# Queries and keys as two fp16 halves: attention scores as three half products in a fused 16-sequence kernel

## The chip, the cores and the metric

The program runs on one core of a Trainium2 chip. A core has a matrix engine (PE, with its weight loads shown apart as PEld), a vector engine (DVE), a scalar engine (ACT), GpSimd (POOL) and a sync engine that issues transfers (SP). The metric is the device time of one execution in microseconds (us). Matmul operands come from SBUF, the results land in PSUM; the kernel uses the eight PSUM banks as five rotating working banks `W`, one bank `L` and two banks `Cb`.

## The reference

Sixteen sequences of 375 tokens and 128 channels pass through five layers: a token mixer with a softmax over 31 taps followed by a 31-tap convolution to 512 channels, SELU and a projection back (345 tokens remain); an attention with 8 heads of width 64; a small mixture of 8 experts; a linear attention; and a routed mixture of 64 experts. The change is in the first attention:

```
xn = layernorm(h) * gamma + beta
q, k, v = split(xn @ w_qkv.T + b_qkv)
content   = einsum(q + u_bias, k)
pos_score = einsum(q + v_bias, pos)
attn = softmax((content + pos_score) * 64 ** -0.5)
out  = einsum(attn, v) @ w_out.T + b_out
```

The kernel puts `q + u` and `q + v` of a head on top of each other in 128 partitions, and the head's keys and positions likewise, so that one product with 128 contracted rows gives content and position score together.

## The kernel before, in words

The main part is a software pipeline over the 16 sequences ("batches", `every_batch`). One `iteration` runs the attention of batch b (role `a`), the 8-expert layer of batch b-1 (`f`), the linear attention and the routing of batch b-2 (`l`), parts of the token mixer of batches b+4 and b+5 (`tm`, `tl`), and a share of the convolution, which is done for a pair of batches over two iterations. The same order is written out once for each engine. Nothing is scheduled at run time: each engine goes through its own list, in order, and waits on semaphores.

An iteration has three parts. The **head** turns the normalised rows of b and adds the attention output of b-1. The **projection stage** has 15 points `r`, in the order of `PROJ`: q0 k0 q1 q2 k1 q3 q4 k2 q5 q6 k3 q7 v0 v1 v2. At each point PE does a projection as three fp16 products (`mm3`) into a `W` bank; PE, ACT and DVE add what hangs on other tables: `MIX_AT` puts the token mixer's transposes on points 1, 4, 7, 11 (ACT copies them out as `bandT`) and the products that use `bandT` on points 2, 5, 9, 13 (ACT copies them to `y`); `FULL.ln2 = 6` is where PE turns the normalised rows of b-1 (DVE makes them at point 4, copies the turned rows out at point 7 as `xT` and splits them into `mx_hl`); `FULL.gate = 9` is where PE computes the gate logits from `xT` (DVE takes them at point 10, ACT makes their exponential at point 12); `tok_logits` follows the last point and needs the last `y`. Each point also has a few convolution products. The **step stage** has 28 steps. For each of the 24 units (head, third of the queries) PE makes the scores `S` (a 115 x 345 tile), DVE takes the negated row maximum (`nmax`), ACT the exponential (`Pm`), one step later PE turns it (`T`) and ACT copies it to `PT`; expert products `hid` and `Y` of b-1, the products with V, and convolution products stand between. After the pipeline, 64 experts run in a stage of their own.

The queries leave PSUM by one ACT instruction per head (line 1471), the keys by two DVE instructions per pair of heads (lines 1966 and 1967), since the two heads of a pair go to different partitions. A bank is free for its next use when the signal in `FREED` comes. `every_batch` is preceded by a setup that splits weights (`weights_low`) and places the positions beside the keys (`copy_positions`).

Of the kernel before, what the change touches and what calls it, by code (L numbers as in the profile page):

```python
# [8 lines left out]
F16 = mybir.dt.float16  # L9
# [10 lines left out]
A = TOK // J  # L20
# [16 lines left out]
WS = 16.0  # L37
ALPHA = 1.6732632423543772848170429916717
# [236 lines left out]
FREED |= {("k", g): ("k_ready", g + 1, 0) for g in range(H0 // 2)}  # L275
# [53 lines left out]
def build(nc, dram, out, per):  # L329
# [19 lines left out]
    with ctx:  # L349
# [88 lines left out]
        Q = qv[:, 0:H0 * TOK].rearrange("p (h t) -> p h t", h=H0)  # L438
# [4 lines left out]
        KP = area_k[:, 0:H0 * TOK].rearrange("p (h t) -> p h t", h=H0)  # L443
# [70 lines left out]
        s_posu = ctx.enter_context(nc.semaphore("setup_pos_used"))  # L514
        s_setup = ctx.enter_context(nc.semaphore("setup_done"))
# [486 lines left out]
        def _(pe):  # L1002
# [235 lines left out]
            def iteration(ro):  # L1238
# [36 lines left out]
                for s in range(STEPS):  # L1275
                    if ro.a is not None and s < UNITS:
                        h, j = s // J, s % J
                        step(ro, ("S", s), lambda w: mm(w[0:A, 0:TOK], Q[:, h, j * A:(j + 1) * A], KP[:, h, :]))
                    late(ro.l, ro.order.late.get(s), ro.tl)
                    if ro.a is not None and 1 <= s <= UNITS:  # L1280
                        pe.wait_ge(p_ready.h, p_ready.at(ro.a, s))
                        step(ro, ("T", s - 1), lambda w: turn_p(w, s - 1))
                    if ro.f is not None and s in ro.order.hid:
                        hidden(ro, ro.order.hid[s])
                    if ro.parity == 1 and ro.pair is not None and s == W2_STEP:
                        for r in range(2):
                            tok_out(ro.pair, r)
                    conv_at(ro, STEP0 + s)
                    if ro.a is not None and pair_at(s, 2) is not None:
                        attend_pair(ro, pair_at(s, 2))  # L1290
                    if ro.f is not None and s in ro.order.down:
                        down(ro, ro.order.down[s])
# [36 lines left out]
            pe.wait_ge(s_posu, H0 // 2)  # L1329
# [48 lines left out]
        def _(act):  # L1378
# [86 lines left out]
            def iteration(ro):  # L1465
                for at in range(FRONT):
                    conv_at(ro, at)
                for r, (name, h) in enumerate(PROJ):
                    if ro.a is not None and name == "q":
                        bank = wait_full(act, ro, ("q", h))  # L1470
                        act.activation(Q[:, h, :], bank[:, 0:TOK], ACT.Identity, bias=q_b[:, h:h + 1],  # L1471
                                       scale=DH ** -0.5 / WS).then_inc(q_ready.h, 1)
                    if ro.a is not None and name == "v":
                        bank = wait_full(act, ro, ("v", h))
                        act.activation(V[:, h, :], bank[0:A, :], ACT.Copy).then_inc(v_ready.h, 1)
                    if ro.tm is not None and r in MIX_AT:
                        tok_band(ro.tm, MIX_AT[r])
                    late(ro.l, ro.order.late.get(r - len(PROJ)))
                    if ro.f is not None and r == ro.order.gate + 3:
                        act.wait_ge(gexp_in.h, gexp_in.at(ro.f, 1))  # L1480
                        act.activation(gl[:, :], gl[:, :], ACT.Exp).then_inc(gexp_out.h, 1)
                    conv_at(ro, FRONT + r)
# [43 lines left out]
            def round_weights():  # L1526
                act.wait_ge(s_split, 16 * 6)
                act.activation(w_hl[:, 0, 0:WIDE].rearrange("p (h r d) -> p h r d", h=H0, r=2), q_twice, ACT.Copy, scale=WS)
                act.activation(w_hl[:, 0, WIDE:], w_stage[:, H0 * DH:], ACT.Copy, scale=WS).then_inc(s_whi, 1)

            def copy_positions(g):

                act.wait_ge(s_pos, g + 1)
                act.wait_ge(s_lo, NPROD * (OC - 1) + 5)
                act.activation(KP[0:DH, 2 * g + 1, :], W[g][0:DH, 0:TOK], ACT.Copy)
                act.activation(KP[DH:, 2 * g, :], W[g][DH:, 0:TOK], ACT.Copy).then_inc(s_posu, 1)

# [66 lines left out]
        def _(dve):  # L1604
# [333 lines left out]
            def iteration(ro):  # L1938
# [24 lines left out]
                for r, (name, n) in enumerate(PROJ):  # L1963
                    if ro.a is not None and name == "k":
                        bank = wait_full(dve, ro, ("k", n))
                        dve.tensor_scalar(KP[0:DH, 2 * n, :], bank[0:DH, 0:TOK], 1 / WS, k_b[0:DH, n:n + 1], ALU.mult, ALU.add)
                        dve.tensor_scalar(KP[DH:, 2 * n + 1, :], bank[DH:, 0:TOK], 1 / WS, k_b[DH:, n:n + 1],  # L1967
                                          ALU.mult, ALU.add).then_inc(k_ready.h, 1)
# [67 lines left out]
            def weights_low():  # L2036
                dve.wait_ge(s_whi, 1)
                q_halves = w_hl[:, :, 0:WIDE].rearrange("p x (h r d) -> p x h r d", h=H0, r=2)
                for copy in range(2):
                    dve.scalar_tensor_tensor(q_halves[:, 1, :, copy, :], q_twice[:, :, copy, :], WS,  # L2040
                                             q_halves[:, 0, :, copy, :], ALU.mult, ALU.subtract)
                dve.scalar_tensor_tensor(w_hl[:, 1, WIDE:], w_stage[:, H0 * DH:], WS, w_hl[:, 0, WIDE:],
                                         ALU.mult, ALU.subtract).then_inc(s_setup, 1)

            def biases():
# [4 lines left out]
                done(dve.tensor_scalar(q_b[:, :], q_b[:, :], DH ** -0.5, None, ALU.mult))  # L2050
# [17 lines left out]
            for i in range(LAG, CHUNKS + LAG + 2):  # L2068
# [148 lines left out]
```

## Time and profile before

| | us |
|---|---|
| median of 3 runs | 2408.83 |
| lowest, highest | 2405.95, 2411.47 |
| the profiled execution | 2405.53 |
| its span, first to last instruction | 2403.8 |
| PE busy | 1994.7 (83%) |
| DVE busy | 1468.8 (61%) |
| ACT busy | 857.2 (36%) |
| POOL busy | 812.4 (34%) |

Setup takes the first 200 us, the pipeline runs to about 2000 us, the rest is the expert stage. An iteration takes 110 to 130 us, of which the projection stage takes 18. Busy time of PE includes the latency of pipelined products, so the pace of products is read from the starts of successive ones. A wait is shown in brackets behind the instruction that was late, with the engine whose work ended it.

### The profile page before, as it was taken

To read this page: it belongs to the slowest core of one execution; us is meant where nothing else is said; L and a number is where in the kernel's file an instruction comes from. 1 tells how busy PE (TensorE), PEld (TensorE's weight loads), DVE (VectorE), ACT (ScalarE), POOL (GpSimd) and SP (SyncE) were. 2 spreads that over 40 slices of the span, in tenths; PEclk is the share of its full clock that TensorE was granted. 3 is DMA by queue.
4 is the path that set the end of the run, shared out by engine and by line. 5 is a ranking of instruction groups with operands and counts; after the bars stand their busy time and mean duration, and the time that the engine had idled before them with its cause. 6 is when DMAs were issued, how large, how long until landed. Compare 5 with 4: busy or idle time off the path is not lost. (4 is left out here: it accounts for less than half of the span.)

```text
span 2403.8 us, 48851 instructions
## 1 busy us (share of the span) xinstructions
PE 1994.7 (83%) x16960; PEld 1596.6 (66%) x16960; DVE 1468.8 (61%) x4358; ACT 857.2 (36%) x2169; POOL 812.4 (34%) x641
## 2 busy tenths in 40 slices
PE   3578998999999989998999899999997787346660
PEld 2577877887787778777877788777875555224430
DVE  4785365676767666766676767676756757524440
ACT  2353453434344424342434344434333342012110
POOL 3340000023233213221423223131505143768885
PEclk9989999999999989998999999999999998667775
DMA  6674743444244323432333234132300000037765
GB/s 198 204 268 157 255 164 122 156 125 124 76 125 132 95 70 111 128 100 61 112 119 99 77 92 132 65 93 74 112 1 10 6 4 20 11 79 130 117 95 71
DMA packets 167611, 251.75 MB, mean 105 GB/s; under 512 B 67380, under 2 KB 123012, under 8 KB 166609
## 3 DMA queue, kind: packets, MB, share of 16 engines
q10 hardware_dynamic: 43672, 153.59, 19.4%
q0 software_dynamic: 56688, 51.20, 10.0%
q1 hardware_dynamic: 67016, 43.91, 7.0%
q8 instruction: 138, 2.26, 0.4%
q14 instruction: 97, 0.79, 0.1%
HBM read 203.09 MB, written 87.40 MB: 121 GB/s over the span
## 5 line engine op out<-in xcount | busy, mean ns | idle before, releaser
L1004 PE MATMUL Cb<-seq_hi,ring 128*128 128x174 f16 x4544 | 599.1, 241 | 29.8 <-DVE seq_lo L1672 20.7
L1004 PE MATMUL Cb<-seq_lo,ring 128*128 128x174 f16 x2272 | 530.9, 241 | 0.0
L920 POOL DMA_INDIRECT slots_dram<-rows,slot_i x384 | 459.0, 1195 | 119.9 <-issue 119.9
L908 POOL TENSOR_TENSOR rstd<-ve,minus_half 115x3 f32<-115x3 f32 x64 | 70.4, 1101 | 1144.5 <-DVE ve L1736 655.6
L1004 PEld LDWEIGHTS Cb<-seq_hi,ring 128*128 128x128 f16 x4544 | 406.2, 98 | 60.2 <-DVE seq_lo L1672 21.2
L1004 PE MATMUL W<-area_k,qv 128*115 128x345 f32 (+1 forms) x1536 | 432.6, 480 | 13.3 <-DVE h L1923 8.8
L1496 ACT ACTIVATE area_h<-W,nmax 115x345 f32<-115x345 f32 x384 | 210.2, 547 | 651.6 <-DVE nmax L1988 633.7
L1988 DVE TENSOR_REDUCE nmax<-W 115x1 f32<-115x345 f32 x384 | 196.8, 513 | 271.0 <-PE W L1004 236.8
L1177 PEld LDWEIGHTS W<-ident,area_h 115*115 115x115 f32 x1152 | 166.4, 182 | 114.1 <-ACT area_h L1496 40.2
L1004 PEld LDWEIGHTS Cb<-seq_lo,ring 128*128 128x128 f16 x2272 | 222.8, 98 | 17.4 <-issue 0.2
L1907 DVE SCALAR_TENSOR_TENSOR area_h<-area_h,W 128x345 f32<-128x345 f32 x256 | 131.4, 514 | 142.6 <-ACT area_h L1463 118.1
L1004 PEld LDWEIGHTS W<-area_k,qv 128*115 128x115 f32 (+1 forms) x1536 | 163.5, 163 | 82.2 <-issue 21.6
L1004 PE MATMUL W<-w2eT,area_h 128*115 128x128 f32 x1536 | 200.7, 282 | 19.8 <-DVE area_h L1907 12.8
L1004 PE MATMUL W<-mx_hl,w_hl 128*128 128x345 f16 x960 | 193.3, 317 | 26.9 <-DVE area_h L2014 22.3
L1177 PE MATMUL W<-ident,area_h 115*115 115x115 f32 x1152 | 187.3, 272 | 32.8 <-ACT area_h L1496 24.8
L1004 PEld LDWEIGHTS W<-w2eT,area_h 128*115 128x115 f32 x1536 | 182.2, 184 | 30.9 <-DVE area_h L1907 16.2
L1502 ACT ACTIVATE area_k<-W 115x345 f32<-115x345 f32 x384 | 173.0, 450 | 7.0 <-PE W L1177 6.5
L1471 ACT ACTIVATE qv<-W,q_b 128x345 f32<-128x345 f32 x128 | 69.9, 549 | 201.7 <-PE W L1004 201.6
L1463 ACT ACTIVATE area_h<-W 128x345 f32<-128x345 f32 x288 | 132.2, 459 | 21.6 <-DVE area_h L1907 13.5
L1004 PEld LDWEIGHTS W<-mx_hl,w_hl 128*128 128x128 f16 x960 | 94.1, 101 | 53.9 <-DVE area_h L2014 25.0
L1004 PE MATMUL W<-x_hl,w_hl 128*128 128x345 f16 x576 | 114.2, 311 | 1.6 <-DVE area_k L1967 1.6
L1923 DVE SCALAR_TENSOR_TENSOR h<-W,comb,h 115x128 f32<-115x128 f32 x384 | 110.3, 343 | 4.9 <-PE L L1004 0.5
(233 smaller groups left out, 2930.7 us busy)
## 6 DMA issues: line engine op xcount, KB each, us to landing
ring<-filters_dram ACTq DMA_DIRECT2D x252, 512.0 KB, 4.0
filters_dram<-ring ACTq DMA_DIRECT2D x36, 512.0 KB, 4.8
slots_dram<-in_empty_slots POOLq DMA_DIRECT2D x8, 1544.0 KB, 14.0
area_k<-slots_dram SPq DMA_DIRECT2D x64, 193.0 KB
band<-band_dram SPq DMA_DIRECT2D x64, 189.0 KB, 4.3
slots_dram<-rows,slot_i POOLq DMA_INDIRECT x384
x_win<-in_xpad SPq DMA_DIRECT2D x16, 252.0 KB
qv<-in_wc POOLq DMA_DIRECT2D x2, 1984.0 KB, 10.4
```

Of the source, the lines that this page charges most:

```text
L908: pool.tensor_tensor(rstd[g][:, :], ve[g][:, :], minus_half[:, :], ALU.pow)\
L920: pool.indirect_dma_start(out=slots_d, out_offset=bass.IndirectOffsetOnAxis(ap=slot_i[parity(b)][:, m:m + 1], axis=0), in_=rows[parity(b)] ...
L1004: return pe.matmul(o, l, r, start=start, stop=stop)
L1177: last = pe.transpose(w[0:A, i * A:(i + 1) * A], Pm[:, u % 2, i * A:(i + 1) * A], ident[0:A, 0:A])
L1463: act.activation(th[:, n % 2, :], bank[:, 0:TOK], ACT.Tanh, scale=0.5 / WS).then_inc(th_ready.h, 1)
L1471: act.activation(Q[:, h, :], bank[:, 0:TOK], ACT.Identity, bias=q_b[:, h:h + 1], scale=DH ** -0.5 / WS).then_inc(q_ready.h, 1)
L1496: act.activation(Pm[:, s % 2, :], bank[0:A, 0:TOK], ACT.Exp, bias=nmax[:, s % 2:s % 2 + 1], accum_out=psums[:, s // J, s % J:s % J + 1]).t ...
L1502: act.activation(pt_of(u), bank[0:A, 0:TOK].rearrange("p (i a) -> p i a", i=J), ACT.Copy)\
L1907: dve.scalar_tensor_tensor(dst, th[:, n % 2, :], 1.0, bank[:, 0:TOK], ALU.add, ALU.mult)\
L1923: ins = dve.scalar_tensor_tensor(dst[:, s], bank[0:A, s], scale, h1[:, s], ALU.mult, ALU.add)
L1988: dve.tensor_reduce(nmax[:, s % 2:s % 2 + 1], bank[0:A, 0:TOK], AX.X, ALU.max, negate=True).then_inc(nmax_ready.h, 1)
```

## The change

Scale factors are chosen so that a query bank already holds the scaled query: its weights get the factor `QS` = 4, the keys and positions are divided by `K_DOWN` = 32. In the space of one fp32 tile each, `Q_hl` and `KP_hl` hold the fp16 rounding of the values (index 0) and the fp16 rest (index 1).

- PE: a unit's scores are high x high, high x low and low x high (`mm3`, already used by the projections) and no longer one fp32 product.
- Queries: ACT writes the rounding, DVE the rest from the same bank; the bank is free after DVE.
- Keys: ACT writes the biased keys as fp32 to `th` (also the scratch of the 8-expert layer's tanh), waits for that instruction, and writes both heads' roundings; DVE then subtracts. The bank is free after ACT's first instruction.
- Setup: DVE gets `positions_low`, eight instructions behind `weights_low`, and PE waits for it before the pipeline.

```diff
-FREED |= {("k", g): ("k_ready", g + 1, 0) for g in range(H0 // 2)}
+FREED |= {("k", g): ("k_biased", g + 1, 0) for g in range(H0 // 2)}
...
@@ tensor engine @@
-                        step(ro, ("S", s), lambda w: mm(w[0:A, 0:TOK], Q[:, h, j * A:(j + 1) * A], KP[:, h, :]))
+                        step(ro, ("S", s), lambda w: mm3(w[0:A, 0:TOK], [Q_hl[:, i, h, j * A:(j + 1) * A] for i in range(2)],
+                                                         [KP_hl[:, i, h, :] for i in range(2)]))
...
-            pe.wait_ge(s_posu, H0 // 2)
+            pe.wait_ge(s_poslo, H0 // 2)
@@ scalar engine @@
-                        act.activation(Q[:, h, :], bank[:, 0:TOK], ACT.Identity, bias=q_b[:, h:h + 1],
-                                       scale=DH ** -0.5 / WS).then_inc(q_ready.h, 1)
+                        act.activation(Q_hl[:, 0, h, :], bank[:, 0:TOK], ACT.Identity, bias=q_b[:, h:h + 1])\
+                            .then_inc(q_hi.h, 1)
+                    if ro.a is not None and name == "k":
+
+                        bank = wait_full(act, ro, ("k", h))
+                        if h >= 2:
+                            act.wait_ge(k_ready.h, k_ready.at(ro.a, h - 1))
+                        elif ro.kind == "full" and ro.before == "full":
+                            act.wait_ge(hid_ready.h, hid_ready.at(back(ro.f, 1), NHID))
+                        act.activation(th[:, h % 2, :], bank[:, 0:TOK], ACT.Identity, bias=k_b[:, h:h + 1],
+                                       scale=1 / (K_DOWN * WS)).then_inc(k_biased.h, 1)
+                        act.wait_ge(k_biased.h, k_biased.at(ro.a, h + 1))
+                        act.activation(KP_hl[0:DH, 0, 2 * h, :], th[0:DH, h % 2, :], ACT.Copy)
+                        act.activation(KP_hl[DH:, 0, 2 * h + 1, :], th[DH:, h % 2, :], ACT.Copy).then_inc(k_hi.h, 1)
@@ vector engine @@
+                    if ro.a is not None and name == "q":
+                        bank = wait_full(dve, ro, ("q", n))
+                        dve.wait_ge(q_hi.h, q_hi.at(ro.a, n + 1))
+                        dve.scalar_tensor_tensor(Q_hl[:, 1, n, :], bank[:, 0:TOK], q_b[:, n:n + 1], Q_hl[:, 0, n, :],
+                                                 ALU.add, ALU.subtract).then_inc(q_ready.h, 1)
                     if ro.a is not None and name == "k":
-                        bank = wait_full(dve, ro, ("k", n))
-                        dve.tensor_scalar(KP[0:DH, 2 * n, :], bank[0:DH, 0:TOK], 1 / WS, k_b[0:DH, n:n + 1], ALU.mult, ALU.add)
-                        dve.tensor_scalar(KP[DH:, 2 * n + 1, :], bank[DH:, 0:TOK], 1 / WS, k_b[DH:, n:n + 1],
-                                          ALU.mult, ALU.add).then_inc(k_ready.h, 1)
+                        dve.wait_ge(k_hi.h, k_hi.at(ro.a, n + 1))
+                        for half, h in (slice(0, DH), 2 * n), (slice(DH, 2 * DH), 2 * n + 1):
+                            ins = dve.tensor_tensor(KP_hl[half, 1, h, :], th[half, n % 2, :], KP_hl[half, 0, h, :], ALU.subtract)
+                        ins.then_inc(k_ready.h, 1)
...
+            def positions_low(g):
+                dve.wait_ge(s_posu, g + 1)
+                for half, h in (slice(0, DH), 2 * g + 1), (slice(DH, 2 * DH), 2 * g):
+                    ins = dve.scalar_tensor_tensor(KP_hl[half, 1, h, :], W[g][half, 0:TOK], 1 / K_DOWN, KP_hl[half, 0, h, :],
+                                                   ALU.mult, ALU.subtract)
+                ins.then_inc(s_poslo, 1)
...
-                done(dve.tensor_scalar(q_b[:, :], q_b[:, :], DH ** -0.5, None, ALU.mult))
+                done(dve.tensor_scalar(q_b[:, :], q_b[:, :], QS, None, ALU.mult))
+                done(dve.tensor_scalar(k_b[:, :], k_b[:, :], 1 / K_DOWN, None, ALU.mult))
...
                     weights_low()
+                    for g in range(H0 // 2):
+                        positions_low(g)
```

How the order on the engines changes is shown at two places of the projection stage. First ACT, points 0 to 5 (`qv` holds queries, `area_k` keys, `area_h` contains `th`). Before:

```order
L1471 ACTIVATE qv<-W,q_b 128x345
L1390 ACTIVATE bandT<-L 126x384
L1471 ACTIVATE qv<-W,q_b 128x345
L1395 ACTIVATE y<-L,tok_bias 128x96
L1471 ACTIVATE qv<-W,q_b 128x345
L1390 ACTIVATE bandT<-L 126x384
```

And now:

```order
L1479 ACTIVATE qv<-W,q_b 128x345
L1488 ACTIVATE area_h<-W,k_b 128x345
L1491 ACTIVATE area_k<-area_h 64x345
L1492 ACTIVATE area_k<-area_h 64x345
L1398 ACTIVATE bandT<-L 126x384
L1479 ACTIVATE qv<-W,q_b 128x345
L1403 ACTIVATE y<-L,tok_bias 128x96
L1479 ACTIVATE qv<-W,q_b 128x345
L1488 ACTIVATE area_h<-W,k_b 128x345
L1491 ACTIVATE area_k<-area_h 64x345
L1492 ACTIVATE area_k<-area_h 64x345
L1398 ACTIVATE bandT<-L 126x384
```

Three instructions for a pair's keys now stand ahead of `bandT` at points 1 and 4 (and 7). The second place is DVE, points 1 to 7 (`xh` are the normalised rows of b-1, `xT` the turned ones). Before:

```order
L1966 TENSOR_SCALAR area_k<-W,k_b 64x345
L1967 TENSOR_SCALAR area_k<-W,k_b 64x345
L1966 TENSOR_SCALAR area_k<-W,k_b 64x345
L1967 TENSOR_SCALAR area_k<-W,k_b 64x345
L1746 TENSOR_SCALAR xh<-h,mv,rstd 115x128 x3
L1966 TENSOR_SCALAR area_k<-W,k_b 64x345
L1967 TENSOR_SCALAR area_k<-W,k_b 64x345
L1974 COPY xT<-W 128x345
```

And now, from point 0:

```order
L1987 SCALAR_TENSOR_TENSOR qv<-W,q_b,qv 128x345
L1992 TENSOR_TENSOR area_k<-area_h,area_k 64x345 x2
L1987 SCALAR_TENSOR_TENSOR qv<-W,q_b,qv 128x345 x2
L1992 TENSOR_TENSOR area_k<-area_h,area_k 64x345 x2
L1766 TENSOR_SCALAR xh<-h,mv,rstd 115x128 x3
L1987 SCALAR_TENSOR_TENSOR qv<-W,q_b,qv 128x345 x2
L1992 TENSOR_TENSOR area_k<-area_h,area_k 64x345 x2
L1999 COPY xT<-W 128x345
```

The query rests are new, and `xh` and `xT` still stand behind the keys of points 4 and 7, whose two instructions now read what ACT wrote and not the bank.

## Rows read from the trace of the kernel before

**Rows 1.** The page's 40 slices of 60 us: granted clock of PE, tenths

```profile
PEclk9989999999999989998999999999999998667775
```

**Rows 2.** Windows: a projection stage, its step stage, the next step stage

```profile
core 0: us, PE busy (x) PEld busy (x) DVE busy (x) ACT busy (x) POOL busy (x), PEclk, DMA share, GB/s
1243.00:1260.00 17.00, 17.00 (x175) 13.25 (x173) 12.03 (x43) 8.96 (x20) 13.26 (x12) 1.00 0.47 138
1260.00:1362.00 102.00, 92.81 (x819) 76.06 (x818) 70.21 (x209) 39.42 (x105) 21.53 (x18) 1.00 0.27 82
1380.00:1482.00 102.00, 100.38 (x943) 83.87 (x942) 70.89 (x217) 41.76 (x113) 25.28 (x23) 1.00 0.36 108
```

**Rows 3.** Timeline of PE in one step: start us, length us, instruction

```profile
1204.83 0.77 PE L1004 MATMUL W<-area_k,qv 128*115 128x345 f32 x2
1205.43 0.47 PE L1177 MATMUL W<-ident,area_h 115*115 115x115 f32 x3
1205.73 0.61 PE L1004 MATMUL W<-mx_hl,w_hl 128*128 128x345 f16 x3
1206.18 0.24 PE L1004 MATMUL Cb<-seq_lo,ring 128*128 128x174 f16 x1
```

**Rows 4.** Waits of PE from 440 to 1880 us: total, times, longest

```profile
PE W L1004 <- DVE area_h L2014: 17.8, 12, 2.2
PE W L1177 <- ACT area_h L1496: 15.2, 16, 2.1
```

**Rows 5.** Weight loads, shapes apart: count, busy us, mean ns, idle before

```profile
L1004 PEld LDWEIGHTS W<-mx_hl,w_hl 128*128 128x128 f16 x960 | 94.1, 101 | 53.9 <-DVE area_h L2014 25.0 <-DVE area_h L1913 4.0 <-DVE h L1923 1.5
L1004 PEld LDWEIGHTS W<-w_hl,x_hl 128*115 128x115 f16 x144 | 16.5, 131 | 4.9 <-DVE gl L1883 0.4
```

**Rows 6.** ACT and DVE instructions, shapes apart: count, busy us, mean ns

```profile
L1471 ACT ACTIVATE qv<-W,q_b 128x345 f32<-128x345 f32 x128 | 69.9, 549 | 201.7 <-PE W L1004 201.6
L1536 ACT ACTIVATE area_k<-W 64x345 f32<-64x345 f32 x4 | 1.8, 454 | 0.0
L1752 DVE TENSOR_TENSOR mx_hl<-xT,mx_hl 128x345 f16<-128x345 f32 x16 | 8.3, 519 | 0.5
```

**Rows 7.** Timeline of a projection stage, its points 1 to 9, all engines

```profile
1242.95 0.60 PE L1004 MATMUL W<-x_hl,w_hl 128*128 128x345 f16 x3
...
1244.82 0.37 PE L1004 MATMUL L<-bandT,x_win 126*32 126x96 f32 x8
...
1246.41 0.60 PE L1004 MATMUL W<-x_hl,w_hl 128*128 128x345 f16 x3
...
1247.49 0.49 ACT L1390 ACTIVATE bandT<-L 126x384 f32<-126x384 f32 x1 [0.79 <-PE L L1032]
...
1248.13 0.37 PE L1004 MATMUL L<-bandT,x_win 126*32 126x96 f32 x8
1248.25 0.86 DVE L1746 TENSOR_SCALAR xh<-h,mv,rstd 115x128 f32<-115x128 f32 x3
1249.27 0.48 PE L1164 MATMUL W<-ident,xh 115*128 115x115 f32 x3
1249.97 0.60 PE L1004 MATMUL W<-x_hl,w_hl 128*128 128x345 f16 x3
...
1251.82 0.52 DVE L1974 COPY xT<-W 128x345 f32<-128x345 f32 x1
...
1252.46 0.77 PE L1004 MATMUL W<-gate0T,xT 128*115 128x8 f32 x6
```

**Rows 8.** The same stage, its end: last `y`, then the logits on PE

```profile
1258.29 0.33 ACT L1395 ACTIVATE y<-L,tok_bias 128x96 f32<-128x96 f32 x1
...
1259.28 1.02 PE L1004 MATMUL L<-wlT,x_T 128*96 128x124 f32 x8
```

**Rows 9.** End of setup: DVE, then PE's wait for it

```profile
185.66 0.77 DVE L1700 TENSOR_TENSOR conv_s<-Cb,conv_s 128x348 f32<-128x348 f32 x1
...
191.12 7.34 PE L1004 MATMUL Cb<-w2T,selu 128*115 128x128 f32 x48 [5.05 <-DVE selu L1681]
```

More of the change, by code:

```diff
@@ L37 @@
 WS = 16.0
+QS = 4.0
+K_DOWN = QS * DH ** 0.5
 ALPHA = 1.6732632423543772848170429916717
@@ L437, in build @@
         qv = sb("qv", [128, H0 * TOK + J * H0 * DH])
-        Q = qv[:, 0:H0 * TOK].rearrange("p (h t) -> p h t", h=H0)
+        Q_hl = qv[:, 0:H0 * TOK].bitcast(F16).rearrange("p (x h t) -> p x h t", x=2, h=H0)
         V = qv[0:A, H0 * TOK:].rearrange("p (j n) -> p j n", j=J)
@@ L442, in build @@
         area_k = sb("area_k", [128, H0 * TOK + 3 * J * TOK])
-        KP = area_k[:, 0:H0 * TOK].rearrange("p (h t) -> p h t", h=H0)
+        KP_hl = area_k[:, 0:H0 * TOK].bitcast(F16).rearrange("p (x h t) -> p x h t", x=2, h=H0)
         PT = area_k[0:A, H0 * TOK:].rearrange("p (r j t) -> p r j t", r=3, j=J)
@@ L514, in build @@
         s_posu = ctx.enter_context(nc.semaphore("setup_pos_used"))
+        s_poslo = ctx.enter_context(nc.semaphore("setup_pos_low_ready"))
         s_setup = ctx.enter_context(nc.semaphore("setup_done"))
@@ L541, in build @@
         mx_split = Signal("mix_x_split")
+        q_hi = Signal("q_hi_ready", H0)
         q_ready = Signal("q_ready", H0)
+        k_biased = Signal("k_biased", H0 // 2)
+        k_hi = Signal("k_hi_ready", H0 // 2)
         k_ready = Signal("k_ready", H0 // 2)
@@ L1527, in round_weights @@
                 act.wait_ge(s_split, 16 * 6)
-                act.activation(w_hl[:, 0, 0:WIDE].rearrange("p (h r d) -> p h r d", h=H0, r=2), q_twice, ACT.Copy, scale=WS)
+                act.activation(w_hl[:, 0, 0:WIDE].rearrange("p (h r d) -> p h r d", h=H0, r=2), q_twice, ACT.Copy, scale=QS)
                 act.activation(w_hl[:, 0, WIDE:], w_stage[:, H0 * DH:], ACT.Copy, scale=WS).then_inc(s_whi, 1)
@@ L1534, in copy_positions @@
                 act.wait_ge(s_lo, NPROD * (OC - 1) + 5)
-                act.activation(KP[0:DH, 2 * g + 1, :], W[g][0:DH, 0:TOK], ACT.Copy)
-                act.activation(KP[DH:, 2 * g, :], W[g][DH:, 0:TOK], ACT.Copy).then_inc(s_posu, 1)
+                act.activation(KP_hl[0:DH, 0, 2 * g + 1, :], W[g][0:DH, 0:TOK], ACT.Copy, scale=1 / K_DOWN)
+                act.activation(KP_hl[DH:, 0, 2 * g, :], W[g][DH:, 0:TOK], ACT.Copy, scale=1 / K_DOWN).then_inc(s_posu, 1)
             tok_exp(0)
@@ L2039, in weights_low @@
                 for copy in range(2):
-                    dve.scalar_tensor_tensor(q_halves[:, 1, :, copy, :], q_twice[:, :, copy, :], WS,
+                    dve.scalar_tensor_tensor(q_halves[:, 1, :, copy, :], q_twice[:, :, copy, :], QS,
                                              q_halves[:, 0, :, copy, :], ALU.mult, ALU.subtract)
```

## The prediction

> **What bounds the kernel now.** I read four views, in this order. The page first: PE is busy 83% of the span, DVE 61%, ACT 36%, and the expert stage at the end, where the granted clock falls [rows 1], has no part in the change. Then the windows of one iteration. In a projection stage PE is busy all 17 of 17 us at the full clock (2.4 GHz), while DVE has 12.0 and ACT 9.0 us of work; in the two step stages that follow a pair it is busy 92.8 and 100.4 of 102 us [rows 2]. So PE sets the pace nearly everywhere, and a PE instruction that gets shorter shortens the kernel, unless it stands where PE was waiting anyway. Third, the timeline of one step, which gives the pace of products by the distance of their starts [rows 3]. Last, the timeline of a projection stage, to see how much earlier than needed each thing arrives that PE asks ACT and DVE for [rows 7, 8]. That view decides the forecast: these margins are 0.1 to 0.7 us. PE is at 17 of 17 not because others are far ahead, but because they are just in time.
>
> **Scores on PE: what is removed.** A unit's fp32 product is two passes in the records; it starts at 1204.83 and the next group at 1205.43, so 0.60 us. Three fp16 products over the same 345 columns take from 1205.73 to 1206.18, so 0.45 us [rows 3]. The gain is 0.15 us per unit, with 24 x 16 = 384 units 57.6 us. Not all of it is on the path. Where PE waits, what it did between the source of the late result and the wait is in that wait's shadow. In two step stages PE is idle 9.2 + 1.6 = 10.8 us [rows 2], a wait lasts (17.8 + 15.2) / (12 + 16) = 1.2 us [rows 4], so there are about 9 waits in 48 units. With one score product in the shadow of each, 39 of 48 count: -46.8 us, the value I take. The ends are -57.6 (none in a shadow) and -36 (two for each wait). A fp16 product with 115 weight columns and 345 moving ones does not occur before, so its pace is bounded by neighbours: 0.15 us for 345 columns with 128 weight columns [rows 3], and below that nothing; weight loads of 115 fp16 columns take 131 ns against 101 ns for 128 [rows 5], still under the 150 ns of a product, so I leave 0.45.
>
> **Keys in the projection stage: the wait that is added.** Today DVE takes both heads' keys from the bank. The bank of k1 is full at 1246.41 + 0.60 = 1247.01 and DVE starts the next thing in its list, `xh`, at 1248.25: 1.24 us [rows 7]. Now the chain is ACT with bias (0.55, as the queries' instruction), ACT's own wait, two ACT copies of 64 x 345 (0.45 each), then two DVE subtractions (0.52 each, as the nearest fp16 rest) [rows 6], with four handovers; each of these I put at 0.05 us, between nothing and the 0.12 us that pass between the end of `xT`'s copy at 1252.34 and the product that needs it at 1252.46 [rows 7]. Sum: 0.55 + 0.90 + 1.04 + 0.20 = 2.69 us, 1.45 us more than today. The copies read SBUF, where the row's instruction reads PSUM; their bounds are 0.3 (by width, if the fixed part went) and 0.55 us. DVE and ACT are in order, so everything behind the keys in both lists comes later, and PE stops at it:
>
> - Point 2, `bandT` behind k0's three ACT instructions. k0 is full at 1243.55, ACT is through at +1.55 = 1245.10, `bandT` takes 0.49, a handover 0.05: 1245.64. PE wants it at 1244.82 [rows 7]. Stall 0.8 us.
> - Points 5 and 6, behind k1. `bandT` at 1247.01 + 1.55 + 0.54 = 1249.10, wanted at 1248.13: 1.0. Then `xh`, 1.45 later than 1249.11, wanted at 1249.27, a margin of 0.16 [rows 7]: 1.3 in all, in which the 1.0 is contained.
> - Point 9, the gate logits, behind k2 and `xT`: 1.45 less the margin of 0.12 [rows 7]: 1.3 us.
> - After point 14, `tok_logits` waits for the last `y`. k3 delays DVE's gate work, this ACT's exponential, this the last `y`. Margin 1259.28 - 1258.62 = 0.66 [rows 8]: 0.8 us.
>
> Iterations 1 to 11 have the first three (3.4 us each, 37.4 us), 1 to 10 the last (8.0 us); iteration 0 has no gate work and pays 0.8 + 1.0 = 1.8 us; iterations 12 to 15 have no token mixer and pay twice 1.3 (10.4 us). Together +57.6 us. Bounds: half of it, 29 us, if copies and handovers come out near their lower ends (the chain then adds some 0.8 us and the margins take their part), and 75 us if each stall is 0.3 us longer because `th` costs more or the SELU instructions of the convolution, which ACT also has in this stage of every other iteration, fall in between.
>
> A rule of the Trainium skill bears on the copies ("VectorE: DVE Perf Modes", section on the TRN2 errata for SBUF sources): an ACT instruction that reads SBUF has a fixed part of 224 cycles and not of 172. By it each copy is 0.04 us longer than the row from PSUM [rows 6], a pair of heads 0.09 us, and the sum about 4 us higher. The row has no SBUF source, so I keep its value.
>
> **Query rests.** Eight DVE instructions of about 0.52 us [rows 6] per batch are 4.2 us in a stage where DVE has 5 idle us [rows 2]; the keys save it 0.1. They cost nothing by themselves: the rest of q0 falls where DVE waited for k0, those of q1 and q2 before k1, and a query's bank has at least four other banks' turns before it comes again. If that cover were gone, each would cost up to 0.4 us, 50 us in all; the stalls above stretch the stage and make it wider. The first scores need all rests; the last is made behind the gate work, some 0.7 us early.
>
> **Setup.** `positions_low` puts 8 x 0.52 = 4.2 us between the weights' rests and the convolution sums at 185.66, and PE waits 5.05 us for what follows from these [rows 9]: +4.2 us, between 3.3 and 4.7.
>
> **Sum.** The profiled execution took 2405.53 us, 1.7 more than its span. -46.8 + 57.6 + 4.2 = +15.0 gives 2420.5 us. The median of the runs shown is 3.3 us above the profiled one, so I say 2424 us.
>
> **Rivals.**
>
> 1. The gain wins. The added chain is cheap (copies at 0.3 us, handovers hidden), the stalls are 29 us or less: 2408.8 - 46.8 + 29 + 4 = 2395 us; with everything at its good end, 2384. For it: the instruction lengths are latencies, and ACT and DVE overlap the ends of instructions without a wait between. Against it: ACT waits for itself between bias and copies, and the two copies and the two subtractions start in different partition halves, as the two instructions for the keys did that take the whole 1.24 us today [rows 7].
> 2. PE's clock falls. The new stalls of around 1 us stand four in 18 us. The profile grants 2.4 GHz in most slices, a little less in some of the pipeline, and clearly less in the expert stage, where PE waits much [rows 1]. If each iteration got one stretch at 1.2 GHz that costs it 2 us more, 15 of them are 30 us: 2454 us. Against it: in the window with 9.2 idle us the clock is 1.00 throughout [rows 2].
> 3. Three products are no cheaper than hoped. If the 30 ns by which a 115-column fp16 load is longer [rows 5] shows in each of three products, a unit gains 0.06 us, 18.7 us in all, and the time is 2408.8 - 18.7 + 57.6 + 4.2 = 2452 us. Against it: one load runs beside one product, and 131 is below 150 ns. The Trainium skill ("TensorE: Matmul & The Clock Gate", section on weight-path perf modes) says that the fast weight load is on only with 128 weights and a type other than fp32; the trace agrees, with its 131 against 101 ns. That rule takes the fast load from the new scores.
> 4. The effects cancel, within the noise: stalls of 40 us with the gain taken, 2406 us.
>
> **How the numbers follow.** Chances: my forecast 0.50, rival 1 0.22, rival 2 0.12, rival 3 0.06, rival 4 0.10. The likeliest case by itself is 2410 to 2440 us. The range that leaves 2 in 10 outside goes from rival 1 to rival 2: 2394 to 2454. Below 2404 us (faster by over 0.2%, about what a measurement of this kernel can tell) lies rival 1 with its worse end cut off: 0.22. Within 0.2%: rival 4 and the low edge of the forecast: 0.13. Slower: 0.65.
>
> **What would show it.** The first two products of a unit's scores start 0.15 us apart, and the next group 0.45 us after the first; if that is 0.54, rival 3 holds. A projection stage, from the first query product to the first scores, grows from 18.0 to about 22 us, with waits of PE for `bandT`, `xh`, `xT` and `y` of 0.8 to 1.4 us; if it stays under 20, the chain was overpriced and rival 1 holds. A step stage gets 2.5 to 3.5 us shorter. More of the slices at 8 or below would mean rival 2. The setup's wait for SELU grows from 5.05 to about 9.2 us. I am wrong if `bandT` and `xT` arrive in time, or if DVE, with the rests added, comes late to the first row maximum.

## The result, and the profile after

| | us |
|---|---|
| median before, 8 runs on the same chip | 2407.48 (2402.32 to 2415.05) |
| median after, 8 runs | 2449.59 (2443.84 to 2452.14) |
| ratio of the times, 95% interval | 1.0171 [1.0155, 1.0187] |
| predicted | 2424, range 2394 to 2454 |

The kernel became slower, as forecast, and the time lies in the range, though above the 2410 to 2440 us that I had called the likeliest case. The change costs 41 us where 15 were forecast, almost three times as much. The first lines of the page after: busy time of each engine, then the shares of PE in 40 slices and the granted clock in tenths.

```profile
span 2446.6 us, 50202 instructions
...
PE 1967.7 (80%) x17344; PEld 1623.8 (66%) x17344; DVE 1528.9 (62%) x4495; ACT 953.4 (39%) x2361; POOL 816.1 (33%) x641
...
PE   3577998999898979897999899989997887437660
...
PEclk9988999999999999998999999999999998768675
```

PE is busy 27 us less than before and the span is 43 us longer: some 70 us of new waits. The waits of PE in the changed kernel between 210 and 2000 us (total, times, longest) say where they are:

```profile
PE W L1184 <- ACT area_h L1516: 27.5, 40, 1.8
PE L L1011 <- ACT bandT L1398: 24.5, 25, 1.7
...
PE W L1011 <- DVE xT L1999: 20.1, 14, 2.1
...
PE W L1171 <- DVE xh L1766: 15.3, 15, 3.1
...
PE W L1011 <- DVE qv L1987: 5.0, 6, 1.4
```

`bandT`, `xT` and `xh` are the three that the prediction named. `area_h L1516` is the exponential of a step (`Pm`), which PE awaits before it can turn it; in the same stretch of the kernel before, it came 27 times with 24.8 us in all (the line stands under "Scores alone"), so it grew by 2.7 us only.

To see which part of the span grew, I cut each trace at the first query product, the first score product and the next first query product of every iteration. The lengths (us) are differences of starts in the timelines. "Projection" is from the first query product to the first scores, "step" the rest of an iteration, and the last iteration's step part goes up to the expert stage.

| | starts at | projection, it. 0 | 1 to 11 | 12, 13 | 14, 15 | step, 0 to 13 | step, 14, 15 | experts | span |
|---|---|---|---|---|---|---|---|---|---|
| before | 203.2 | 19.0 | 195.7 | 29.9 | 23.9 | 1367.4 | 296.1 | 268.5 | 2403.8 |
| after | 211.6 | 21.3 | 254.5 | 38.8 | 37.5 | 1331.4 | 282.8 | 268.8 | 2446.6 |
| difference | +8.4 | +2.3 | +58.8 | +8.9 | +13.7 | -36.0 | -13.4 | +0.3 | +42.8 |

A projection stage of iteration 9 in detail (start, length, instruction, and in brackets the idle time before it with what ended it). It starts at 1270.95 and its first scores at 1294.05; the stage before took 18.0 us [rows 2, 7, 8].

```profile
1274.56 0.37 PE L1011 MATMUL L<-bandT,x_win 126*32 126x96 f32 x8 [0.84 <-ACT bandT L1398]
...
1276.15 0.60 PE L1011 MATMUL W<-x_hl,w_hl 128*128 128x345 f16 x3
...
1276.79 0.55 ACT L1488 ACTIVATE area_h<-W,k_b 128x345 f32<-128x345 f32 x1 [0.35 <-PE W L1011]
...
1277.37 0.49 ACT L1491 ACTIVATE area_k<-area_h 64x345 f16<-64x345 f32 x1
...
1277.88 0.49 ACT L1492 ACTIVATE area_k<-area_h 64x345 f16<-64x345 f32 x1
1278.39 0.49 ACT L1398 ACTIVATE bandT<-L 126x384 f32<-126x384 f32 x1
1278.40 1.04 DVE L1992 TENSOR_TENSOR area_k<-area_h,area_k 64x345 f16<-64x345 f32 x2 [1.34 <-ACT area_k L1492]
...
1278.93 0.37 PE L1011 MATMUL L<-bandT,x_win 126*32 126x96 f32 x8 [0.99 <-ACT bandT L1398]
...
1279.47 1.06 DVE L1766 TENSOR_SCALAR xh<-h,mv,rstd 115x128 f32<-115x128 f32 x3
...
1280.66 0.51 PE L1171 MATMUL W<-ident,xh 115*128 115x115 f32 x3 [0.43 <-DVE xh L1766]
...
1284.71 0.52 DVE L1999 COPY xT<-W 128x345 f32<-128x345 f32 x1
...
1285.36 0.77 PE L1011 MATMUL W<-gate0T,xT 128*115 128x8 f32 x6 [1.43 <-DVE xT L1999]
...
1292.67 0.33 ACT L1403 ACTIVATE y<-L,tok_bias 128x96 f32<-128x96 f32 x1
...
1293.13 1.08 PE L1011 MATMUL L<-wlT,x_T 128*96 128x124 f32 x8 [0.80 <-ACT y L1403]
...
1294.05 0.60 PE L1011 MATMUL W<-area_k,qv 128*115 128x345 f16 x3
```

The chain of the keys can be read off: bank of k1 full at 1276.75, bias, two copies, two subtractions, `xh` at 1279.47. Behind it PE stands for `bandT`, `xh`, `xT` and `y`, all four.

And two steps of the scores on PE, in the same iteration:

```profile
1298.95 0.60 PE L1011 MATMUL W<-area_k,qv 128*115 128x345 f16 x3
1299.38 0.47 PE L1184 MATMUL W<-ident,area_h 115*115 115x115 f32 x3
...
1301.58 0.60 PE L1011 MATMUL W<-area_k,qv 128*115 128x345 f16 x3
1302.71 0.55 PE L1184 MATMUL W<-ident,area_h 115*115 115x115 f32 x3 [0.54 <-ACT area_h L1516]
```

The first unit shows the gain: the next group starts 0.43 us after the scores, not 0.60 as before [rows 3]. The second shows where a part of it goes: PE is through early and waits 0.54 us for the exponential.

### The profile page after: what moved, and what is told of

The parts are those of the page before. It is cut to its first block and busy times, and to the rows that moved or that the text cites. A ratio compares the mean times of both kernels' runs of the same rounds, so it can differ in the third digit from the quotient of the medians.

```text
span 2446.6 us, 50202 instructions
## 1 busy us (share of the span) xinstructions
PE 1967.7 (80%) x17344; PEld 1623.8 (66%) x17344; DVE 1528.9 (62%) x4495; ACT 953.4 (39%) x2361; POOL 816.1 (33%) x641
## 5 line engine op out<-in xcount | busy, mean ns | idle before, releaser
L1011 PEld LDWEIGHTS Cb<-seq_hi,ring 128*128 128x128 f16 x4544 | 407.9, 98 | 61.4 <-DVE seq_lo L1692 21.3
L1516 ACT ACTIVATE area_h<-W,nmax 115x345 f32<-115x345 f32 x384 | 210.1, 547 | 605.7 <-DVE nmax L2013 588.9
L1011 PE MATMUL W<-area_k,qv 128*115 128x345 f16 (+1 forms) x1920 | 375.0, 389 | 17.1 <-DVE h L1943 8.8
L1011 PEld LDWEIGHTS W<-area_k,qv 128*115 128x115 f16 (+1 forms) x1920 | 189.8, 139 | 95.4 <-issue 24.5
L1011 PE MATMUL W<-mx_hl,w_hl 128*128 128x345 f16 x960 | 195.3, 320 | 29.4 <-DVE area_h L2039 23.9
L1184 PEld LDWEIGHTS W<-ident,area_h 115*115 115x115 f32 x1152 | 160.4, 183 | 71.2 <-ACT area_h L1516 33.8
L1479 ACT ACTIVATE qv<-W,q_b 128x345 f16<-128x345 f32 x128 | 68.0, 549 | 150.6 <-PE W L1011 149.0
L1011 PE MATMUL W<-x_hl,w_hl 128*128 128x345 f16 x576 | 121.8, 327 | 1.6 <-DVE qv L1987 1.3
L1992 DVE TENSOR_TENSOR area_k<-area_h,area_k 64x345 f16<-64x345 f32 x128 | 66.3, 518 | 78.3 <-ACT area_k L1492 77.3
```

The costliest lines, as they stand in the source:

```text
L1011: return pe.matmul(o, l, r, start=start, stop=stop)
L1184: last = pe.transpose(w[0:A, i * A:(i + 1) * A], Pm[:, u % 2, i * A:(i + 1) * A], ident[0:A, 0:A])
L1479: act.activation(Q_hl[:, 0, h, :], bank[:, 0:TOK], ACT.Identity, bias=q_b[:, h:h + 1])\
L1516: act.activation(Pm[:, s % 2, :], bank[0:A, 0:TOK], ACT.Exp, bias=nmax[:, s % 2:s % 2 + 1], accum_out=psums[:, s // J, s % J:s % J + 1]).t ...
L1992: ins = dve.tensor_tensor(KP_hl[half, 1, h, :], th[half, n % 2, :], KP_hl[half, 0, h, :], ALU.subtract)
```

## The experiments

All kernels were timed beside the kernel before on the same chip, whose median was 2405.28 us (13 runs) for the first four and 2405.98 us (7 runs) for the last three ("key chain alone", "ACT's order alone", "and positions later"). The row "after" repeats the result above, with its own runs of the kernel before. Times of different groups are best compared by their ratios. The lengths of the stages, cut as above:

| | time, us | ratio to before [95%] | projection, all | it. 12 to 15 of it | step, all |
|---|---|---|---|---|---|
| before (profile above) | | | 268.5 | 53.8 | 1663.5 |
| after | 2449.59 | 1.0171 [1.0155, 1.0187] | 352.0 | 76.3 | 1614.1 |
| scores alone | 2372.04 | 0.9854 [0.9837, 0.9870] | 268.4 | 53.8 | 1632.0 |
| no query rests | 2448.80 | 1.0183 [1.0162, 1.0205] | 347.6 | 72.3 | 1617.9 |
| key rests last | 2405.88 | 0.9995 [0.9984, 1.0006] | 300.6 | 60.9 | 1628.2 |
| and copies behind `bandT` | 2379.01 | 0.9883 [0.9866, 0.9899] | 276.4 | 61.0 | 1621.3 |
| key chain alone | 2473.99 | 1.0283 [1.0257, 1.0309] | 346.9 | 72.2 | 1655.4 |
| ACT's order alone | 2438.82 | 1.0142 [1.0125, 1.0159] | 343.1 | 76.7 | 1612.5 |
| and positions later | 2372.79 | 0.9855 [0.9839, 0.9872] | 276.2 | 60.9 | 1621.5 |

**Scores alone.** Only PE's part of the change, on the kernel before:

```diff
-step(ro, ("S", s), lambda w: mm(w[0:A, 0:TOK], Q[:, h, j * A:(j + 1) * A], KP[:, h, :]))
+step(ro, ("S", s), lambda w: mm3(w[0:A, 0:TOK], [Q_hl[:, 0, h, j * A:(j + 1) * A]] * 2, [KP_hl[:, 0, h, :]] * 2))
```

> The kernel before with only the PE part of the change: queries and keys are written once, as fp16, by the instructions of before, and a unit's scores are three fp16 products of that one rounding with itself (the rests are left out). Theory A (the gain on PE is real, the loss is PE's waits behind the key chain of ACT and DVE): 384 units gain 0.15 us less what stands in the shadow of waits, 2407 - 47 = 2360 us, ratio 0.980; projection stages keep their 18 us. Theory B (PE gains little, the scores' 115-column loads show): 2390 to 2407 us. Theory C (PE's clock falls when there is less work on it): 2375 us or more, with more slices below 2.4 GHz.

This kernel leaves out both rests and adds up the product of the roundings three times, so its scores are three times too large; it serves for the time alone.

Measured: 2372.04 us, 2405.28 x (1 - 0.9854) = 35 us faster. The gain is real, and the projection stages are what they were (268.4 against 268.5 us). It is smaller than the 46.8 us of the sum, and lies between theory A (2360 us) and theory C (2375 or more). The clock has a small part in this at most: by the mean granted clocks of the step stages of iterations 0 to 13, PE ran there for some 68 us at 1.2 GHz and for 61 before (an estimate from these means), which is worth 3.5 us at most. The waits of PE over the whole program tell why; first before, then scores alone:

```profile
PE W L1177 <- ACT area_h L1496: 24.8, 27, 2.1
PE W L1004 <- DVE area_h L2014: 23.5, 16, 2.2
...
PE W L1177 <- DVE area_h L2014: 6.1, 13, 0.9
```

```profile
PE W L1177 <- ACT area_h L1496: 36.0, 46, 2.4
...
PE W L1004 <- DVE area_h L2014: 25.0, 16, 2.2
...
PE W L1177 <- DVE area_h L2014: 9.6, 19, 1.1
```

There are 19 more waits of PE for an exponential, 11 us more in total, and 5 us more of waits for `OT`, the attention output that DVE scales at line 2014. Steps in which PE used to be just busy enough to cover row maximum and exponential are no longer covered.

**No query rests.** The changed kernel without DVE's eight rests of the queries per batch; its third score product takes the rounding of the queries in place of their rest:

```diff
-                    if ro.a is not None and name == "q":
-                        bank = wait_full(dve, ro, ("q", n))
-                        dve.wait_ge(q_hi.h, q_hi.at(ro.a, n + 1))
-                        dve.scalar_tensor_tensor(Q_hl[:, 1, n, :], bank[:, 0:TOK], q_b[:, n:n + 1], Q_hl[:, 0, n, :],
-                                                 ALU.add, ALU.subtract).then_inc(q_ready.h, 1)
```

> The changed kernel without DVE's eight query rests per batch (the products with them use the rounding again). Theory A: PE waits for the key chain, not for these; the first three stalls stay, only the wait before the first scores in the last four iterations goes: 2449 - 8 = 2441 us, ratio to before 1.014. Theory D (DVE is overloaded in the projection stage by 4.2 us per batch): 2449 - 35 or more, 2414 us or less.

Measured: 2448.80 us; its interval [1.0162, 1.0205] overlaps that of the changed kernel. Taking away 70 us of DVE work (128 instructions of 0.57 us in the last rows of this document) gives nothing in total, not even the 8 us that I expected under theory A: iterations 1 to 11 have 254.0 us of projection stage against 254.5. Only iterations 12 to 15, where PE has little else to do, get 4.0 us shorter, and the step stages are 3.8 us longer. DVE's load by these rests is not the cause (theory D wanted 35 us or more).

**Key rests last.** In DVE's list of a point the two subtractions move behind what else hangs on that point (`xh`, `xT`, the gate work):

```diff
-                    if ro.a is not None and name == "k":
-                        dve.wait_ge(k_hi.h, k_hi.at(ro.a, n + 1))
-                        for half, h in (slice(0, DH), 2 * n), (slice(DH, 2 * DH), 2 * n + 1):
-                            ins = dve.tensor_tensor(KP_hl[half, 1, h, :], th[half, n % 2, :], KP_hl[half, 0, h, :], ALU.subtract)
-                        ins.then_inc(k_ready.h, 1)
...
+                    if ro.a is not None and name == "k":
+                        dve.wait_ge(k_hi.h, k_hi.at(ro.a, n + 1))
+                        for half, h in (slice(0, DH), 2 * n), (slice(DH, 2 * DH), 2 * n + 1):
+                            ins = dve.tensor_tensor(KP_hl[half, 1, h, :], th[half, n % 2, :], KP_hl[half, 0, h, :], ALU.subtract)
+                        ins.then_inc(k_ready.h, 1)
```

> The changed kernel with DVE's two key rests moved behind the other work of their point (behind xh at point 4, xT and mx_hl at point 7, the gate work at point 10). Theory A: xh and xT come as early as before, so their part of the stalls goes, 0.6 us behind k1 and 1.5 us behind k2 in 15 iterations, and the gate chain is earlier: 2449 - 32 - 6 = about 2411 us, ratio 1.002; the waits for bandT stay. Theory D: same work on DVE, 2445 to 2450 us.

Measured: 2405.88 us, 44 us less than the changed kernel, with the same instructions (expected were 38 less). The stage of iteration 9 now takes 19.75 us:

```profile
1249.25 0.85 DVE L1766 TENSOR_SCALAR xh<-h,mv,rstd 115x128 f32<-115x128 f32 x3
...
1251.21 0.37 PE L1011 MATMUL L<-bandT,x_win 126*32 126x96 f32 x8 [0.99 <-ACT bandT L1398]
...
1252.35 0.46 PE L1171 MATMUL W<-ident,xh 115*128 115x115 f32 x3
...
1255.41 0.68 PE L1011 MATMUL W<-gate0T,xT 128*115 128x8 f32 x6
```

`xh` and `xT` are in time and their brackets are gone; PE's waits for `bandT`, on ACT, stand as they were.

**And copies behind `bandT`.** In ACT's list the wait for `th` and the two copies move behind `tok_band`, in which ACT copies `bandT`:

```diff
-                        act.wait_ge(k_biased.h, k_biased.at(ro.a, h + 1))
-                        act.activation(KP_hl[0:DH, 0, 2 * h, :], th[0:DH, h % 2, :], ACT.Copy)
-                        act.activation(KP_hl[DH:, 0, 2 * h + 1, :], th[DH:, h % 2, :], ACT.Copy).then_inc(k_hi.h, 1)
...
+                    if ro.a is not None and name == "k":
+                        act.wait_ge(k_biased.h, k_biased.at(ro.a, h + 1))
+                        act.activation(KP_hl[0:DH, 0, 2 * h, :], th[0:DH, h % 2, :], ACT.Copy)
+                        act.activation(KP_hl[DH:, 0, 2 * h + 1, :], th[DH:, h % 2, :], ACT.Copy).then_inc(k_hi.h, 1)
```

> The third kernel, and on ACT the two copies of the keys' rounding stand behind bandT in their point (the biased keys still ahead of it). Theory A: bandT is 1.0 us earlier at points 2 and 5 and its stall falls to about 0.1 us (only the 0.55 us instruction with the bias stands ahead): 20 us less than the third kernel, about 2391 us, ratio 0.993. Theory D: no difference from it. If the query rests or the first scores now wait for late key rests, 2400 us or more.

Measured: 2379.01 us, another 27 us (20 were expected), and 1.17% faster than before. The wait for `bandT` is gone as well:

```profile
1226.52 0.55 ACT L1488 ACTIVATE area_h<-W,k_b 128x345 f32<-128x345 f32 x1 [0.27 <-PE W L1011]
1226.97 0.48 ACT L1398 ACTIVATE bandT<-L 126x384 f32<-126x384 f32 x1
...
1227.75 0.37 PE L1011 MATMUL L<-bandT,x_win 126*32 126x96 f32 x8
```

Iterations 1 to 11 have 196.3 us of projection stage, as before the change (195.7). Two remainders stay. Iterations 12 to 15 still take 61.0 us and not 53.8. And in iteration 1 PE waits for its last `bandT`, which stands on ACT behind three instructions of the convolution's SELU that the key chain pushed back:

```profile
321.91 0.37 PE L1011 MATMUL L<-bandT,x_win 126*32 126x96 f32 x8 [1.72 <-ACT bandT L1398]
```

**Key chain alone.** The other half of the split: the kernel before, whose keys take the long way (bias on ACT, two copies, two DVE instructions), all in fp32, with fp32 scores:

```diff
+                        act.activation(th[:, h % 2, :], bank[:, 0:TOK], ACT.Identity, bias=k_b[:, h:h + 1],
+                                       scale=1 / WS).then_inc(k_biased.h, 1)
+                        act.wait_ge(k_biased.h, k_biased.at(ro.a, h + 1))
+                        act.activation(KP[0:DH, 2 * h, :], th[0:DH, h % 2, :], ACT.Copy)
+                        act.activation(KP[DH:, 2 * h + 1, :], th[DH:, h % 2, :], ACT.Copy).then_inc(k_hi.h, 1)
...
-                        dve.tensor_scalar(KP[0:DH, 2 * n, :], bank[0:DH, 0:TOK], 1 / WS, k_b[0:DH, n:n + 1], ALU.mult, ALU.add)
...
+                            ins = dve.tensor_tensor(KP[half, h, :], th[half, n % 2, :], KP[half, h, :], ALU.max)
```

> The kernel before with only the key chain of the change: ACT writes the biased keys to th, waits, copies both heads' halves, DVE goes over them in two instructions behind it; everything stays fp32, the scores are the fp32 product, there are no rests of queries or positions. Theory A: this chain alone costs what the projection stages of the changed kernel gained in length, without the query rests' 4 us: +79 us, 2484 us, ratio 1.033. By the sizes in the prediction it would be +58 us, ratio 1.024. Theory D (the load of the query rests matters in combination): 2405 + 40 or less. Theory C (clock): the stages grow as in A and the step stages grow too.

Measured: 2473.99 us, +68 us, with projection stages of 346.9 us, 78.4 more. In the changed kernel it is 83.5. So the chain makes nearly all of the stalls, and neither the fp16 scores nor the query rests are needed for them. The time lies between my two figures, 2484 us by theory A and 2464 by the sizes of the prediction, and its interval holds neither ratio: theory A had the stages right and overlooked that iterations 14 and 15 give 6.9 us of theirs back in their step stages. The two halves nearly add up: -35 + 68 = +33 us, with 4 to 6 us for the setup 37 to 39, against +41 measured.

**ACT's order alone.** The edit of ACT's list from above on the changed kernel, with DVE's subtractions where they were.

> The changed kernel with ACT's two key copies behind bandT, and DVE's order left as changed. Theory A: the stall for bandT behind k1 is contained in that for xh, and that behind k2 in the gate's, so only the one behind k0 goes, 1.0 us in 12 iterations; the keys' chain becomes 0.4 us longer, since bandT now stands inside it, and that is paid twice in 11 iterations (-12 + 9): 2446 us, ratio 1.016. If the waits for bandT add to the others instead, about 24 us go: 2425 us, ratio 1.008.

Measured: 2438.82 us, 11 us less than the changed kernel by the medians and 7 by the ratios, whose intervals overlap; the two edits together give 71. The interval holds neither 1.016 (theory A) nor 1.008, and lies nearer to A. Alone, this edit only saves the wait behind k0 (in iteration 9 its `bandT` is in time 2.69 us after the start of the stage, not 3.61). Behind k1, PE is freed from `bandT` and then stands for `xh` for just as long. PE's waits for `xh` were 15.3 us in the changed kernel, and are now

```profile
PE W L1171 <- DVE xh L1767: 26.5, 15, 3.1
```

**And positions later.** `positions_low` stood between the weights' rests and the convolution sums. It moves behind the last of these:

```diff
-                    for g in range(H0 // 2):
-                        positions_low(g)
...
+                if i == CHUNKS + LAG - 1:
+                    for g in range(H0 // 2):
+                        positions_low(g)
```

> The kernel with key rests last on DVE and key copies behind bandT on ACT, and the eight position rests of the setup moved behind the last convolution sums, where DVE waits 2.5 us for ACT before SELU. Theory A: 2.5 of their 4.3 us get hidden: 2379 - 2.5 = 2376.5 us, ratio 0.987 to before. If PE did not wait for them, the time stays at 2379 us.

Measured: 2372.79 us, 1.45% under the kernel before. The medians put it 6 us under the kernel without this edit, the forecast was 2.5, and the intervals of the two ratios overlap; what the traces show is PE's wait for SELU, which was 9.8 us in the kernel without this edit too and is 7.07 here. In the changed kernel and in this one:

```profile
189.38 4.27 DVE L2073 SCALAR_TENSOR_TENSOR area_k<-W,area_k 64x345 f16<-64x345 f32 x8
...
199.15 7.74 PE L1011 MATMUL Cb<-w2T,selu 128*115 128x128 f32 x48 [9.78 <-DVE selu L1701]
```

```profile
190.89 4.26 DVE L2074 SCALAR_TENSOR_TENSOR area_k<-W,area_k 64x345 f16<-64x345 f32 x8
...
196.74 7.41 PE L1011 MATMUL Cb<-w2T,selu 128*115 128x128 f32 x48 [7.07 <-DVE selu L1702]
```

## Why the prediction was right in sign and wrong in size

The mechanism held: an in-order ACT and an in-order DVE with the key chain ahead of what PE awaits. Undoing the two orders takes the growth of the projection stages from 83.5 to 7.9 us, and the chain alone makes 78.4 of it. The step that failed is the size of the stalls, the term +57.6 us with bounds of 29 and 75. The projection stages grew by 83.5 us, outside these bounds, and only iterations 14 and 15 give theirs back. The other terms missed on the same side. That the time still lies in the range is luck: its upper end, 2454 us, is the price of a falling clock (rival 2), which is not what happened. In the profiled executions +42.8 us stand against +15.0:

| term | forecast | measured | missed by |
|---|---|---|---|
| stalls, iterations 1 to 11 | 45.4 | 58.8 | 13.4 |
| scores, steps of iterations 0 to 13 | -41 (of -46.8) | -36.0 | 5 |
| scores, steps of 14 and 15, and their projection stages | -5.8 + 5.2 | -13.4 + 13.7 | 1 |
| stalls, iterations 0, 12, 13 | 1.8 + 5.2 | 2.3 + 8.9 | 4.2 |
| setup | 4.2 | 8.4 | 4.2 |

- **The key chain: right.** Priced at 2.69 us from the full bank to `xh`, measured 1279.47 - 1276.75 = 2.72 us. Its parts came out as bias 0.55, copies 0.49 each, subtractions 0.52 each. By the rule of the Trainium skill on SBUF sources ("VectorE: DVE Perf Modes", section on the TRN2 errata) I had estimated 0.04 us more per copy than the row I used, 454 ns [rows 6]. The trace agrees; these rows are the two copies (count, then busy us and mean ns), and the copies of "key chain alone", which write fp32 as that row does, took 491 and 487 ns:

```profile
L1491 ACT ACTIVATE area_k<-area_h 64x345 f16<-64x345 f32 x64 | 31.6, 494 | 2.0
L1492 ACT ACTIVATE area_k<-area_h 64x345 f16<-64x345 f32 x64 | 31.2, 487 | 0.8
```

- **The margins: taken for slack, which they hardly were.** I took 0.16 us before `xh`'s transposes, 0.12 before the gate logits and 0.66 before the token logits as slack, and subtracted them from the added 1.45 us. But part of each is the handover, the time between the end of a producer and the start of its consumer, which stays when PE waits. In iteration 9 of the changed kernel PE clearly waits for all three: `xh` ends at 1280.53 and PE starts at 1280.66, `xT` ends at 1285.23 and the product starts at 1285.36, `y` ends at 1293.00 and the logits start at 1293.13. These 0.13 us are the handover; in iterations 1 to 3, 10 and 11 it is 0.05 or 0.06 for `xh` and `xT`. For `bandT` I had put 0.05, and 0.05 it is here (1278.88 to 1278.93). The kernel with both orders put right shows which wait was binding already: in its iteration 9 `xT` is there earlier and the gate logits start 10.21 us after the start of the stage, not 10.34 as before; `xh` is there earlier too, and its transposes start at 7.15 us as before, so that 0.03 of its 0.16 us were slack.
- **The stalls, step by step.** From the start of the stage to the gate logits iteration 9 took 10.34 us before and 14.41 after, in steps of +0.91 (point 2), +1.65 (to `xh`), +1.51 (gate), and +1.03 to the first scores. Forecast were 0.8, 1.3, 1.3 and 0.8. Of the 0.9 us missed here the three handovers make 0.38, and 0.2 is `xh` itself, three instructions in 1.06 us and not 0.86 [rows 7]. The means over iterations 1 to 11 are 1.02, 1.53, 1.49 and 1.30, 1.2 us more than forecast for each iteration; the largest miss lies behind the gate logits. The clock (below) and the 1.7 us that iteration 1 waits for its last `bandT` are parts of it; the rest of that last step is not taken apart.
- **The gain of the scores: right per unit, wrong in number.** A unit that PE leaves at once is 0.16 us shorter. A step stage without long waits (iterations 4, 6, 8), 95.2 us before, is 92.7: 2.5 us, or 16 of 24 units, not 39 of 48. The shadow was counted by the waits of the trace of before; the gain makes new ones. Scores alone measured 35 us for my 46.8, which was at my end for two units per wait (36).
- **Iterations 12 to 15.** The wait of the first scores for the rest of q7, behind the gate work, was priced at nothing, "some 0.7 us early". In iterations 12, 14 and 15 it is late, by 1.01, 1.40 and 1.03 us. Iteration 15:

```profile
1973.46 1.09 PE L1011 MATMUL W<-area_k,qv 128*115 128x345 f16 x6 [1.03 <-DVE qv L1987]
```

  These four stages grow by 22.6 us, not 10.4. In 14 and 15 the growth is 6.9 and 6.7 us each, of which 4.0 and 3.0 lie behind the gate logits, where the forecast had nothing. There all is given back in the same iteration (+13.7, -13.4, while scores alone gained 0.7 in these two step stages): PE used to wait there for the first hidden units of the 8-expert layer, which come from DVE and ACT and lose nothing when PE is late. Before, and after:

```profile
1839.15 2.91 PE L1004 MATMUL W<-w2eT,area_h 128*115 128x128 f32 x12 [3.95 <-DVE area_h L1907]
```

```profile
1883.27 1.57 PE L1011 MATMUL W<-w2eT,area_h 128*115 128x128 f32 x12 [0.25 <-DVE area_h L1927]
```

- **Query rests: nothing in total, as priced**, though one takes 572 ns, not 519, and in iterations 12, 14 and 15 the last one is late, as told above.
- **Setup.** 4.27 us of DVE work for 4.2 forecast, and PE's wait for SELU grew from 5.05 [rows 9] to 9.78 us. That the pipeline starts 8.4 us later in this profile has a second part that need not come from the change: an earlier wait for the convolution sums is 2.47 us in the profile before, 6.60 in that of scores alone, which has no such instructions, 6.74 in that of the changed kernel and 2.52 in that of ACT's order alone, which has them. It lies between 2.5 and 6.8 us in the nine profiles, with and without these instructions; why stays open. Before, and scores alone:

```profile
153.27 0.25 PE L1004 MATMUL Cb<-seq_hi,ring 128*128 128x174 f16 x1 [2.47 <-DVE conv_s L1693]
```

```profile
160.96 0.33 PE L1004 MATMUL Cb<-seq_hi,ring 128*128 128x174 f16 x1 [6.60 <-DVE conv_s L1693]
```

- **Rival 1 (gain wins): refuted**; stages took 23, not under 20 us. **Rival 3 (products no cheaper): refuted.** The weight loads of 115 columns took 133 ns, but a unit leaves PE after 0.44 us (median), not 0.54. **Rival 4 (effects cancel): refuted** by the time. **Rival 2 (clock): the mechanism came, its price did not.** Windows of three projection stages of the changed kernel, of iterations 9, 10 and 15, with the granted clock third from the right:

```profile
1270.95:1294.05 23.10, 18.61 (x185) 14.11 (x183) 15.85 (x54) 15.05 (x32) 16.38 (x14) 1.00 0.41 119
1396.23:1419.80 23.57, 19.94 (x185) 15.28 (x183) 16.11 (x54) 15.46 (x32) 16.27 (x14) 0.93 0.31 88
1954.83:1973.46 18.63, 12.16 (x56) 6.50 (x53) 14.47 (x49) 10.96 (x23) 13.49 (x12) 0.82 0.09 18
```

  In 5 of the stages 1 to 11 (2, 4, 5, 8, 10) the mean is 0.93: PE ran some 3.3 us at 1.2 GHz (0.14 of 23.5), behind its waits. Before, none did. These five take 23.5 us, the five others of 1 to 10 (1, 3, 6, 7, 9) 23.1: 0.4 us each, since the slow stretch shortens the wait that follows (the 0.80 us before the token logits is gone in iteration 10). That is 2 us of the 43, not the 30 of the rival. In the step stages of iterations 0 to 13 PE ran some 68 us at 1.2 GHz and 61 before, as with the scores alone, at most 3.5 us. With the two orders put right, all stages 1 to 11 are at 1.00 again. Stages 12 to 15, all at 1.00 before, are at 0.91, 0.91, 0.82 and 0.82. What that costs differs: in "key chain alone" stages 14 and 15 take 16.8 us at 0.90 and 18.9 at 0.65, but with both orders put right they take 14.92 us each at 0.77 and 0.89, as with the key rests last at 1.00. For 14 and 15 it makes no difference in the end, as their growth is given back; for 12 and 13 it is not separated.

What stays open: how much of the run-to-run spread of the four long step stages (iterations 3, 5, 7, 9: 429 us in the profile before, 416 to 426 in those with fp16 scores, but 425 in key chain alone too, whose scores are fp32) belongs to the change; one profile of each kernel can't tell. Open is also what sets the handover to 0.05 or to 0.13 us.

## What to carry to other kernels

When a handoff between two in-order engines gets longer, its cost is decided by its place in their lists: what is needed last (rests that only the step stage reads) goes behind what the busiest engine awaits next. Here the same instructions cost 1.7% in one order and bring 1.2% in another (1.5% with the order of the setup changed too). And from a margin read in a trace the handover must be taken off before it counts as slack: here a consumer started 0.05 to 0.13 us after its input even when it had clearly been waiting, and a trace that showed 0.12 us and no idle time hid a wait that was already binding.

## What the runs showed of the hardware

- Two ACT instructions on a 345-column tile start 0.45 us apart when the second doesn't wait (1226.52 to 1226.97), and 0.58 us apart when it waits for the first (1276.79 to 1277.37). So ACT's wait for its own last instruction cost 0.13 us here.
- The two copies into different halves of the partitions start 0.51 us apart (1277.37 to 1277.88), without a wait between them.
- From the end of a DVE instruction to the start of the PE instruction that waited for it, 0.13 us passed in iterations 4 to 9 of the changed kernel and 0.05 or 0.06 in the others (`xh` and `xT`).
- `scalar_tensor_tensor` on DVE with a PSUM source and a bias per partition took 572 ns for 345 columns; the subtraction with both sources in SBUF took 518:

```profile
L1987 DVE SCALAR_TENSOR_TENSOR qv<-W,q_b,qv 128x345 f16<-128x345 f32 x128 | 70.5, 572 | 13.6 <-ACT qv L1479 12.2
L1992 DVE TENSOR_TENSOR area_k<-area_h,area_k 64x345 f16<-64x345 f32 x128 | 66.3, 518 | 78.3 <-ACT area_k L1492 77.3
```
